# Block selection, diagonal and band taken from TensorE's score accumulation to VectorE minima on the exponentials

### What is the reference?

```python
mod = (_silu(c) @ wmod).reshape(4, 6, 1, -1)      # sa, ca, ga, sb, cb, gb; ga and gb clamped
h = _layernorm(x) * (1 + ca) + sa
x = x + ga * nsa(h, Wq, Wk, Wv, Wg, Wo)
h = _layernorm(x) * (1 + cb) + sb
x = x + gb * ffn(h, w_gating, w_linear)           # 2048 -> 2 x 8192 -> 2048, gelu(a) * b

# nsa: 16 heads of 128, blocks of BS = 64 keys, SEL = 8 blocks, window 64; q, k rotated
p_cmp = softmax(q @ block_means(k))               # masked to finished blocks
o_cmp = p_cmp @ block_means(v)
sel = top_k(p_cmp + 2 * current_block, 8)         # per query: 8 of 32 blocks
s_full = (q @ k.T) * HD ** -0.5
o_slc = softmax(where(block_selected & causal, s_full, -1e30)) @ v
o_swa = softmax(where(causal & (i - j <= 64), s_full, -1e30)) @ v
o = (o_cmp * g_cmp + o_slc * g_slc + o_swa * g_swa) @ Wo
```

### Which lines change?

There are 18 slots a head in place of 22. A slot's scores are the query-key products alone. The exponential of a slot is then cut by VectorE: `min` with a tile that is 0 where a key is left out and 2^127 where it counts. For the window, `band` writes the minimum with the band to a small buffer `PW`, from those slots that hold the diagonal blocks; for the diagonal it takes the minimum with `tri` in place; for the selection, `select` takes the minimum with a mask tile `M_sb` in place. A mask tile of 128 partitions is made by DMA on SyncE's queue: the two rows of `T_sb` that belong to the tile's two key blocks are each read 64 times (a broadcast). `T_sb`'s rows 32 to 63 now hold 2^127 or 0 (`is_ge` and a scale). There are eight buffers each for exponentials and masks, and the value products follow their slot later than before. Besides, the up projection's weights have four buffers in place of three, two V tiles of the last head move into the last head's own slots, and the loads of `wmod`, `wo` and `xoT` are placed and paced anew.

```diff
         def scores(h, p):
-            if kind == "D":
-                e.wait_ge(f_evA, ACT_NO[("T", h, g)])
...
                 mm = e.matmul(sb[:, c0:c0 + wd], K_sb[:, h % 2, c * 128:(c + 1) * 128],
-                              Q_sb[:, h % 2, qs], start=(n == 0), stop=(kind == "W" and n == 3))
-                n += 1
-            if kind == "D":
-                for (c, q0, wd, c0) in segs:
-                    mm = e.matmul(sb[:, c0:c0 + wd], eexp[:, c * 128:(c + 1) * 128],
-                                  T_sb[:, h % 2, qs], start=False, stop=end and not diag)
-                    if diag:
-                        mm = e.matmul(sb[:, c0:c0 + 128], ident, tri, start=False, stop=end)
+                              Q_sb[:, h % 2, qs], start=(n == 0), stop=(n == len(segs) - 1))
...
+        def load_mask(h, p):
+            g, segs = SLOTS[p]
+            gs = h * NSL + p
+            if gs >= NM:
+                e.wait_ge(pm_rdy, gs - NM + 1)
+            for (c, q0, wd, c0) in segs:
+                src = T_sb[32 + 2 * c:34 + 2 * c, h % 2, g * 512 + q0:g * 512 + q0 + wd]
+                e.dma_start(out=M_sb[:, gs % NM, c0:c0 + wd],
+                            in_=src.unsqueeze(1).broadcast_to([2, 64, wd])
+                            ).then_inc(m_ld[gs % NM], 16)
...
+        def band(h, p):
+            if k == 0:
+                e.tensor_tensor(PW[:, 0, 0, :], heads(P, p), own, ALU.min).then_inc(pw_rdy, 1)
+                e.tensor_tensor(heads(P, p), heads(P, p), tri, ALU.min).then_inc(tri_k, 1)
...
+        def select(h, p):
+            e.wait_ge(m_ld[b], m_val[b])
...
+            e.tensor_tensor(P, P, M_sb[:, b, :], ALU.min).then_inc(pm_rdy, 1)
...
         def pv(h, p):
-                e.wait_ge(p_rdy, gs + 1)
+            e.wait_ge(pm_rdy, gs + 1)
...
             for p in range(NSL):
-                if p in WSEQ:
-                    e.tensor_tensor(P_sb[:, gs % 4, :], P_sb[:, gs % 4, :], swam[:, which, :],
-                                    ALU.mult).then_inc(pw_rdy, 1)
+                if p in BAND:
+                    band(h, p)
+                for q in MASK_AT.get(p, ()):
+                    select(h, q)
...
+MASK_AT = {}
+for _p in range(NSL):
+    MASK_AT.setdefault((2, 3, 4, 4, 5, 6, 7, 8)[_p] if _p < 8 else _p, []).append(_p)
+NP, NM = 8, 8
...
-    wu_sb = V_(DD, [128, 3, 2, NDC, 128], BF16)
+    wu_sb = V_(DD, [128, 4, 2, NDC, 128], BF16)
```

More of the change, by code:

```diff
@@ L21 @@
 CUR = 4194304.0
-KEYOFF = -32768.0
+KEEP = 2.0 ** 127
 EPS = 1e-5
@@ L70, in _consts_for_parity @@
     gen = np.concatenate([B1, B2, B1, B2], 1)
-    c["swam"] = np.concatenate([first, gen], 1).astype(BF)
-    c["tri"] = (KEYOFF * (tk > tq).astype(np.float32)).astype(BF)
+    c["swam"] = (KEEP * np.concatenate([first, gen], 1)).astype(BF)
+    c["tri"] = (KEEP * (tk <= tq).astype(np.float32)).astype(BF)
     return c
@@ L119, in _slots @@
     for g in range(2):
[L120 to L126, removed]
         c0 = 4 * g
         for o in (0, 8):
-            out.append(("D", g, [(o + c0, 0, 512, 0)]))
+            out.append((g, [(o + c0, 0, 512, 0)]))
         for o in (0, 8):
-            out.append(("D", g, [(o + c0 + 1, 128, 384, 0), (o + c0 + 3, 384, 128, 384)]))
-        out.append(("D", g, [(c0 + 2, 256, 256, 0), (8 + c0 + 2, 256, 256, 256)]))
+            out.append((g, [(o + c0 + 1, 128, 384, 0), (o + c0 + 3, 384, 128, 384)]))
+        out.append((g, [(c0 + 2, 256, 256, 0), (8 + c0 + 2, 256, 256, 256)]))
         if g == 1:
@@ L141 @@
 NSL = len(SLOTS)
[L142 to L150, removed]
+LAST_OF_G = {max(i for i, s in enumerate(SLOTS) if s[0] == g): g for g in range(2)}
+BAND = {5 * g + k: [(jl, a, 8 * a + jl) for jl, a in b]
+        for g in range(2) for k, b in enumerate([[(0, 0)], [(0, 1)], [(1, 0), (3, 0)],
+                                                 [(1, 1), (3, 1)], [(2, 0), (2, 1)]])}
+BSEQ = {p: k for k, p in enumerate(sorted(BAND))}
+TRI_SEQ = {p: k for k, p in enumerate(p for p in sorted(BAND) if BAND[p][0][1] == 0)}
+PV_AT = {3: [("W", 0), ("W", 1)], 4: [("W", 2), ("W", 3)], 5: [("W", 4), ("D", 0), ("D", 1)],
[5 rows of a table added]
+G_END = {0: 7, 1: 19}
+MASK_AT = {}
+for _p in range(NSL):
+    MASK_AT.setdefault((2, 3, 4, 4, 5, 6, 7, 8)[_p] if _p < 8 else _p, []).append(_p)
+NP, NM = 8, 8
 N_MM = {"Q": 16, "K": 16, "V": 64}
 COST = {"Q": 1.0, "K": 1.0, "V": 0.26}
+LATE_V = [("V", H - 1, 1), ("V", H - 1, 3)]
+LATE_SLOTS = 5
 def _long_tiles(h):
@@ L161, in _long_tiles @@
     if n == H:
-        return []
-    return [("Q", n, 0), ("Q", n, 1), ("K", n, 0), ("K", n, 1), ("K", n, 2), ("K", n, 3),
-            ("V", n, 0), ("V", n, 1), ("V", n, 2), ("V", n, 3)]
+        return LATE_V
+    qk = [("Q", n, 0), ("Q", n, 1), ("K", n, 0), ("K", n, 1), ("K", n, 2), ("K", n, 3)]
+    if n == H - 1:
+        return qk + [("V", n, 0), ("V", n, 2)]
+    return qk + [("V", n, 0), ("V", n, 1), ("V", n, 2), ("V", n, 3)]
 def _small_at(h):
     n = h + 1
[L170 to L173, removed]
+    at = {1 if h < H - 1 else LATE_SLOTS + 1: [("VC", h, 0)], 11: [("OT", h, 0)]}
+    if h < 12:
+        at[3] = [("MG", h, 0)]
+        at[9] = [("MG", h, 1)]
     if h >= 1:
@@ L176, in _small_at @@
     if n < H:
-        at[16] = [("SC", n, 0)]
-        at[20] = [("T", n, 0)]
-        at[21] = [("T", n, 1)]
+        at[14] = [("SC", n, 0)]
+        at[17] = [("T", n, 0), ("T", n, 1)]
     return at
-MG_OF = [("MG", c // 5, 0 if c % 5 < 3 else 1) for c in range(64)]
+MG_OF = [("MG", c * 24 // 64 // 2, c * 24 // 64 % 2) for c in range(64)]
 MG_BLOCKS = {t: [c for c in range(64) if MG_OF[c] == t] for t in MG_OF}
@@ L190, in _pace @@
     tiles = _long_tiles(h)
-    costs = [COST[t[0]] for t in tiles for _ in range(N_MM[t[0]])]
+    slow = 2 if h == H - 2 else 1
+    costs = [COST[t[0]] * (slow if t[0] == "V" else 1) for t in tiles for _ in range(N_MM[t[0]])]
     ends = [int(x) for x in np.cumsum([N_MM[t[0]] for t in tiles])]
     total = sum(costs)
+    nsl = NSL if h < H - 1 else LATE_SLOTS
     counts, done_at, i, acc = [], {}, 0, 0.0
@@ L196, in _pace @@
         n0 = i
-        while i < len(costs) and (acc < total * (p + 1) / NSL - 1e-6 or p == NSL - 1):
+        while i < len(costs) and (acc < total * (p + 1) / nsl - 1e-6 or p >= nsl - 1):
             acc += costs[i]
@@ L263 @@
            for p in range(NSL)}
-WO_BANK = [6 + u % 2 if u < 8 else (6, 7, 4, 5)[u % 4] for u in range(32)]
+_ot = F_BANK[("OT", H - 1, 1)]
+WO_BANK = [6 + u % 2 if u < 8 else (9 - _ot, _ot, 6, 7)[u % 4] for u in range(32)]
 WO_PRIOR = [max([v for v in range(u) if WO_BANK[v] == WO_BANK[u]], default=None) for u in range(32)]
@@ L275 @@
 STAT_AT[32] = list(range(_v, 32))
-UP_ORDER = [(hc, hf) for hf in range(2) for hc in range(3)] + \
-           [(hc, hf) for hc in range(3, NHC) for hf in range(2)]
+UP_ORDER = [(hc, hf) for hf in range(2) for hc in range(4)] + \
+           [(hc, hf) for hc in range(4, NHC) for hf in range(2)]
 UP_NO = {u: k for k, u in enumerate(UP_ORDER)}
-MOD_SLOT = [i % 8 for i in range(32)] + [i % 4 for i in range(64)]
+MOD_SLOT = [i % 8 for i in range(32)] + [(0, 1, 8, 9)[i % 4] for i in range(64)]
 MOD_AFTER = {3: 0, 6: 1, 9: 2, 12: 3, 15: 4}
@@ L321, in build_nc @@
     x_ld = [sem(f"x_ld{i}") for i in range(4)]
-    wm_ld = [sem(f"wm_ld{i}") for i in range(8)]
+    wm_ld = [sem(f"wm_ld{i}") for i in range(10)]
     w_ld = [sem(f"w_ld{i}") for i in range(2)]
     sw_ld = [sem(f"sw_ld{i}") for i in range(2)]
+    m_ld = [sem(f"m_ld{i}") for i in range(NM)]
     wo_ld = [sem(f"wo_ld{i}") for i in range(NDC)]
     xo_ld = [sem(f"xo_ld{i}") for i in range(NDC)]
-    wu_ld = [sem(f"wu_ld{i}") for i in range(3)]
+    wu_ld = [sem(f"wu_ld{i}") for i in range(4)]
     wl_ld = [sem(f"wl_ld{i}") for i in range(8)]
@@ L379, in build_nc @@
     swp = V_(B + 53376, [128, 2, 1024], BF16)
-    P_sb = V_(B + 57472, [128, 4, 512], BF16)
+    P_sb = [V_(B + 57472 + 1024 * i if i < 4 else DD + 4096 + 1024 * i, [128, 512], BF16)
+            for i in range(NP)]
     Tin = V_(B + 61568, [128, 8, 128], BF16)
@@ L417, in build_nc @@
     clsc = V_(SM + 960, [128, 48], F32)
+    tsc = V_(SM + 1152, [128, 1], F32)
     x_sb = V_(C, [128, 4, D], F32)
@@ L423, in build_nc @@
     WM_OFF = [DD + 16384 + 4096 * i for i in range(4)] + [B + 45184, B + 28672, B + 49280, B + 53376]
+    WM_OFF += [C + 12288, C + 28672]
     wm_sb = [V_(o, [128, NDC, 128], BF16) for o in WM_OFF]
-    wo_sb = [V_(DD + 16384 + 4096 * dc if dc < 4 else A + 4096 * dc, [128, NDC, 128], BF16)
-             for dc in range(NDC)]
+    WO_OFF = [DD + 16384, DD + 20480, A, A + 4096] + [A + 4096 * dc for dc in range(4, NDC)]
+    wo_sb = [V_(o, [128, NDC, 128], BF16) for o in WO_OFF]
     x2 = V_(B, [128, NDC, OT], F32)
     h2 = V_(C, [128, 2, NDC, 512], BF16)
-    wu_sb = V_(DD, [128, 3, 2, NDC, 128], BF16)
-    t2 = V_(A + 12288, [128, 2, 512], BF16)
+    wu_sb = V_(DD, [128, 4, 2, NDC, 128], BF16)
+    t2 = V_(A + 8192, [128, 2, 512], BF16)
     x2b = V_(SC0, [128, 2, 512], BF16)
```

(160 more changed lines are left out.)

54 lines of the change are left out of this document (20 added, 34 removed), and 5 rows, old and new, of the table PV_AT.

### What did one profiled run look like?

One profiled execution on the slowest core, in us unless ns is written; L12 is line 12 of the kernel. 1 busy time (PEld: TensorE's weight loads), 2 busy tenths in 40 slices (PEclk: granted clock), 3 DMA queues, 4 the chain that ended last, 5 costly groups with the idle time before them and its releaser, 6 DMA issues.

```text
span 2533.6 us, 43447 instructions; the slowest of 8 cores (2521.8 to 2533.6 us)
## 1 busy us (share of the span) xinstructions
PE 2383.1 (94%) x17616; PEld 1324.7 (52%) x17616; DVE 602.2 (24%) x1366; ACT 525.8 (21%) x888; POOL 138.1 (5%) x261
## 2 busy tenths in 40 slices
PE   2468999999999999899899999999999999999999
PEld 2345776667777766644344444444444444444444
DVE  4624333343433333326310000110000110000000
ACT  4402333333333333335200000000000000000000
POOL 1011010000001000100000000000000000000000
PEclk9969999999999999999999999999999999999999
DMA  9977555545444541662434444443443439555520
GB/s 232 239 132 125 89 87 90 102 81 109 85 89 90 108 76 39 126 195 75 83 69 82 73 78 82 85 83 70 80 79 72 84 67 174 117 108 118 116 67 34
DMA packets 60144, 252.57 MB, mean 100 GB/s; under 512 B 7728, under 2 KB 8240, under 8 KB 45616
## 3 DMA queue, kind: packets, MB, share of 16 engines
q0 software_dynamic: 37008, 184.76, 41.7%
q1 hardware_dynamic: 22944, 65.03, 7.8%
HBM read 405.15 MB, written 16.78 MB: 167 GB/s over the span
## 4 chain that ended last, share of the span: by engine, by line
PE 84%; DMA 9%; DVE 4%; issue 1%; ACT 1%; SPq 0%; DVEq 0%; ACTq 0%; POOL 0%; POOLq 0%
PE PS L905 34%; PE PS L921 17%; PE PS L607 10%; PE PS L621 7%; PE PS L700 4%; DMA ARENA<-ARENA 4%; DMA ARENA<-xtok 3%; PE PS L793 2%; PE PS L830 2%; PE PS L801 2%; DMA ARENA<-wmod 2%; PE PS L679 1%; PE PS L753 1%; DVE ARENA L1130 1%; PE PS L634 1%
## 5 line engine op out<-in xcount | busy, mean ns | idle before, releaser
L905 PE MATMUL PS<-ARENA 128*128 128x512 bf16 x4096 | 886.6, 380 | 7.7 <-ACT ARENA L1015 7.7
L905 PEld LDWEIGHTS PS<-ARENA 128*128 128x128 bf16 x4096 | 401.2, 98 | 493.0 <-issue 11.4
L921 PE MATMUL PS<-ARENA 128*128 128x512 bf16 x2048 | 442.2, 379 | 0.0
L607 PE MATMUL PS<-ARENA 128*128 128x512 bf16 x1440 | 345.2, 381 | 0.0
L921 PEld LDWEIGHTS PS<-ARENA 128*128 128x128 bf16 x2048 | 200.4, 98 | 241.6
L999 ACT ACTIVATE ARENA<-PS 128x512 bf16<-128x512 f32 x352 | 210.2, 598 | 471.1 <-PE PS L801 316.4
L1324 DVE TENSOR_TENSOR ARENA<-ARENA,PS 128x512 bf16<-128x512 bf16 x128 | 88.0, 688 | 780.3 <-ACT ARENA L1049 780.3
L621 PE MATMUL PS<-ARENA 128*128 128x128 bf16 x4096 | 256.0, 220 | 0.0
L1049 ACT ACTIVATE ARENA<-PS 128x512 bf16<-128x512 f32 x128 | 76.4, 598 | 788.9 <-PE PS L905 788.5
L621 PEld LDWEIGHTS PS<-ARENA 128*128 128x128 bf16 x4096 | 237.8, 98 | 2.5 <-issue 0.5
L607 PEld LDWEIGHTS PS<-ARENA 128*128 128x128 bf16 x1440 | 133.0, 98 | 129.4 <-issue 3.2
(11 more groups left out here) (106 smaller groups left out, 1264.2 us busy)
## 6 DMA issues: line engine op xcount, KB each, us to landing
ARENA<-wu POOLq DMA_DIRECT2D x64, 1024.0 KB, 7.8
ARENA<-wmod POOLq DMA_DIRECT2D x96, 512.0 KB, 12.8
ARENA<-wl POOLq DMA_DIRECT2D x32, 1024.0 KB, 9.0
ARENA<-wqkv POOLq DMA_DIRECT2D x48, 512.0 KB, 10.1
ARENA<-xtok SPq DMA_DIRECT2D x16, 1024.0 KB, 18.4
ARENA<-ARENA SPq DMA_DIRECT2D x96, 128.0 KB, 3.6
ARENA<-wo POOLq DMA_DIRECT2D x16, 512.0 KB, 21.0
ARENA<-xoT SPq DMA_DIRECT2D x16, 512.0 KB, 11.4
```

What stands on the lines that cost most here:

```text
L607: mm = e.matmul(bank(F_BANK[t]), wqkv_sb[:, n % 2, part, dc, :], hT[:, dc, i * 512:(i + 1) * 512], start=(dc == 0), stop=(dc == NDC - 1))
L905: mm = e.matmul(bank(2 * ((k + 2) % 4) + proj), wu_sb[:, hc % 3, proj, dc, :], h2[:, hf, dc, :], start=(dc == 0), stop=(dc == NDC - 1))
L921: mm = e.matmul(bank((2 * dc + hf + 4) % 8), wl_sb[u % 8][:, hl, :], act_at(part * 32 + hl)[:, hf * 512:(hf + 1) * 512], start=(part == 0 ...
```

### What were the times without the change?

| | |
|---|---|
| time, median of 3 runs | 2534.44 us (2532.37 to 2534.79) |
| profiled execution: its time, its span | 2535.14 us, 2533.6 us |
| span of the eight cores | 2521.8 to 2533.6 us |
| granted TensorE clock, mean of a core | 0.984 to 0.987 |
| busy: TensorE, VectorE, ScalarE, GpSimd | 2383.1 (94%), 602.2 (24%), 525.8 (21%), 138.1 us (5%) |
| the attention stage, about | 250 to 1080 us of the span |
| chain of waits: TensorE's share of the span | 84% |

### What did the forecast say?

The prediction took TensorE to bound the attention stage: 2534 us, less 83 us of removed matmul columns, plus 5 us of new waits, gives 2456 us, range 2430 to 2710; faster 0.60, same 0.03, slower 0.37.

### What happened to the run time?

Slower: a run takes 38.6% more time than it did.

The changed kernel takes 3514.57 us (median of 4 runs) where the kernel before takes 2534.61 us: 1.386 times as long, 95% interval 1.3835 to 1.3889. It is 980 us slower, against a forecast of 78 us faster.

What follows compares the result with a forecast made beforehand.

Steps and rivals of the forecast that it cites:

- TensorE is the limit: In the stage where the change acts, TensorE bounds the time, its slices at 8 or 9 tenths; a head takes 53.9 us.
- 24 x 512 columns a head leave it: Mask matmuls, window slots and diagonals removed from TensorE: 5.2 us per head, 83 us over sixteen heads.
- 5 us for new waits: At the first slots of a head, where the masks come late, 5 us were added to the whole kernel's time.
- On all sixteen engines the masks take 8 us of each: A head's mask transfers, 2.36 MB at 18.6 GB/s per engine, spread over all sixteen engines, take 8 us of each.
- The rival: Mask transfers read two partitions, so run on two engines: 63 us per head, some 83 with other loads; near 3000 us; chance 0.36.
- The minima on VectorE: 18 minima of 128x512 at 0.425 us and some 16 narrower: 10 us more per head on an engine busy 24%.
- deeper weight buffers: More buffers for the up projection's weights; the forecast gave nothing for them.

### Why was the prediction wrong, and what the change did?

The main cause is the mask spreads: with all of them but those of the first eight mask tiles left out, the kernel took 2539 us in place of 3513. The change makes each 128-partition mask tile by reading two SBUF rows 64 times each, 2.36 MB a head, and these transfers run at two limits at once:

| each transfer reads | on 2 engines | on 16 engines |
|---|---|---|
| two SBUF partitions, or one | 3513 us (as changed) | 2994 us (one row a transfer) |
| rows of DRAM; 64 partitions | 3159 us (two DRAM rows) | 2657 us (64 partitions a transfer) |

Down the columns the shared partition costs 354 and 337 us; across the rows the two engines cost 519 and 502 us. The two add up, and they explain some 850 of the 980 us. What is left of the mask transfers when both limits are gone is 118 us against the kernel that spreads only the first eight tiles (2657 to 2539 us), or 67 us with half as many transfers (2606 us). The left column's lower time is of one execution, and its source is DRAM; the right column has twice as many transfers, each half as large.

Point by point:

- TensorE is the limit, 24 x 512 columns a head leave it, 83 us in all, and 5 us go to new waits at a head's first slots, where the masks come late. The columns left, but the gain did not come. With only the first eight mask tiles spread, the kernel took 2539 us, 1.0003 times before (0.9972 to 1.0034). This is the lesser of two failed steps: "5 us for new waits" stood for the whole kernel, and the new waits took back all of the 83 us. The masks that come late cost 35 us in the first head alone: its 12 spreads held SyncE's queue for 49.1 us, and the head took 86.5 us where it had taken 51.3. In the heads behind it, which have no mask transfers in this kernel, the change won some 1.5 of its 5.2 us (53.5 us a head, 55.1 before): from 400 to 1000 us TensorE stood 4.0 us a head where it had stood 0.9, and its granted clock was 0.83 in the 10 us behind one such wait. Without the 12 spreads this kernel would take some 2504 us, an estimate from 2539 less 35; it was not run. The forecast compared VectorE's mean load with the span. It did not look at the one place in a head where combination, rotation and the new minima meet in VectorE's order, with TensorE waiting for the last of them. When two value products of the window were issued one slot later there, the wait moved to another band, from 2.08 to 3.80 us, and the kernel took 2559 us. That TensorE waits there for VectorE's order is what these traces show; that another order keeps the gain was not tried.
- On all sixteen engines the masks take 8 us of each, and so cost nothing. This is the step that failed first and cost most, the choice of the likelier of two cases. The trace shows 12.3% of sixteen engines busy, about two, with data moving all the time, and starts that block for up to 4.75 us, or 20 us beside weight loads. The masks held each of two engines for 83 us a head (next point).
- The rival, two engines and near 3000 us, had the right mechanism at 0.36 and too small a price. It took 63 us of masks on each engine, 83 us a head with the weight loads, at 18.6 GB/s per engine, the rate of the rotation's half swaps, whose packets are of 2 KB and read 64 partitions. Measured: 10.8% of sixteen engines over 1000 us are 1728 engine-us; less 8.7 heads of 384 swap packets at 88 ns (4.7% of sixteen engines over 300 us for 2560 packets, where no masks were loaded) that leaves 717 us of 1000 on each of the two engines, or 83 us of masks a head in place of 63. With 21.4% for the weight loads the two were some 95% busy. So a head is about as long as the two engines need, 115.4 us against the 83 us of the rival. On two engines a packet took 57 ns from two SBUF partitions and 47 ns from DRAM rows, swaps counted in: the partitions' limit was missing altogether.
- The minima on VectorE cost 0.422 us each, against the 0.425 us read from the old window product, and VectorE's busy time rose by 8.4 us a head (602.2 to 736.6 us), against the 10 estimated. For the deeper weight buffers the forecast gave nothing: from its first to its last matmul the up projection took 888 us after and 894 before, and whether the buffers did that is not separated.

The Trainium skill, "DMA: Bandwidth & Descriptors", section "Why a DMA increments its semaphore by 16 and not by 1", says that a transfer uses the largest number of engines up to 16 that divides the slowest dimension of size other than 1 of both sides. The runs agree: with 2 (source) and 128 (destination) about two engines were busy, 12.3% of sixteen, and with one row a transfer (64 on both sides) 6 to 8 tenths of all.

The Trainium skill, "SBUF — State Buffer", section "Door 1: The DMA port swizzle (why `[64,N]` ≈ `[32,N]`)", gives each SBUF port that a transfer's partitions reach 27.2 GB/s. The kernel with one row a transfer agrees: with sixteen engines on one partition the plateau was 25 to 31 GB/s, and its 2.36 MB over a head of 83.5 us (208.8 to 1545.0 us for sixteen heads) are 28 GB/s. The two engines of the changed kernel moved 34 GB/s in all, above that figure; no run shows whether they read the same pair of partitions at a time.

### What carries over to other kernels?

Read a broadcast transfer by two numbers before its bytes: over how many engines its outermost dimension spreads it, and how many source partitions feed it. The sign in a profile is a queue that never stops beside a DMA share of a fixed few sixteenths, or high busy tenths beside few GB/s. And before work moves from the engine that bounds the stage to one with a low mean load, look at the place in the loop where the first engine waits for the second: what counts there is the order of the second one's queue, not its mean. And a kernel that leaves a part out has to leave out all of it: eight mask tiles that were kept hid 35 us.

### What did the runs show of the hardware that was not expected?

- Sixteen DMA engines that read one SBUF partition moved 25 to 31 GB/s together, at 123 ns a packet; two engines on two partitions moved 34 GB/s, at 57 ns. From 64 or 128 partitions a packet took 47 ns.
- A start on SyncE's queue, 0.58 us when free, blocked for up to 4.75 us when the spreads ahead of it filled two engines (957 to 977 us), and for 6.6 and 20.3 us when weight loads held these as well. The swaps behind them waited with them, though two of them, alone, moved 0.26 MB in some 1.5 us (277 to 281 us of the kernel that spreads only the first eight mask tiles).
- Each copy from many partitions cut into two halves, for the same bytes, cost 51 us in 16 heads: 384 more transfers, 0.13 us each if it is their number.
